# Graph network on one core: who makes the turned one-hots of the edge sort

## What was changed

The turned one-hots (123 x 1024, f32, from f16 rows) were one comparison on DVE. They now are two operations on ACT: the square of (row − number), then Relu(1 − that), which is 1 where they are equal and 0 elsewhere. ACT does it for step k+1 after its two copies of step k. A new semaphore orders the two operations and lets the queue of SyncE (SP) overwrite the rows only once ACT has read them.

```diff
+    minus_row = sb("minus_row_number", [P, 1])
...
+            st.add(dve.tensor_scalar(minus_row[:, :], row_no[:, :], -1.0, None, ALU.mult))
...
                     sp.wait_ge(s_row_free, k + 1)
+                    sp.wait_ge(s_square, k + 1)
...
                 dve.wait_ge(s_row[half], filled * 64)
                 dve.wait_ge(s_gat, k + 1)
-                dve.tensor_scalar(turned[0:ROWS, half, :], rows_both[0:ROWS, half, :], row_no[0:ROWS, :], None,
-                                  ALU.is_equal).then_inc(s_turned, 1)
                 st.add(alike(same[:, half, :, :], rows[:, half, 0, :], hi16, k))
...
         def _(act):
+            act.sem_inc(s_square, 2)
+
+            def turn(k, half, filled):
+                act.wait_ge(s_row[half], filled * 64)
+                act.wait_ge(s_gat, k + 1)
+                act.activation(turned[0:ROWS, half, :], rows_both[0:ROWS, half, :], ACT.Square,
+                               bias=minus_row[0:ROWS, :]).then_inc(s_square, 1)
+                act.wait_ge(s_square, k + 3)
+                act.activation(turned[0:ROWS, half, :], turned[0:ROWS, half, :], ACT.Relu, bias=g.onecol[0:ROWS, :],
+                               scale=-1.0).then_inc(s_turned, 1)
+
...
                 act.activation(stage[:, r, :, :], row_of[:, ds(k * STEP, STEP), :], ACT.Copy).then_inc(s_stage, 1)
-
+                if follows:
+                    turn(i * DEEP + (r + 1), (r + 1) % 2, i * (DEEP // 2) + ((r + 1) // 2 + 1))
+
+            turn(0, 0, 1)
             all_steps(act, step)
```

More of the change, by code:

```diff
@@ L618, in sort_edges @@
     s_row, s_row_free = [sem(f"s_hi_rows{h}") for h in range(2)], sem("s_hi_rows_free")
-    s_turned = sem("s_hots_turned")
+    s_turned, s_square = sem("s_hots_turned"), sem("s_hots_squared")
     s_hots, s_table, s_cnt, s_gat = (sem(n) for n in ("s_hots_s", "s_start_table", "s_counted", "s_places"))
```

## The computation

```python
def reference(x, src, dst, edge_attr_3, edge_weight1, ...weights):   # 6250 nodes x 32, 200000 edges
    edge_index = jnp.stack([src, dst])
    h = jnp.maximum(_layernorm(x), 0.0)
    x = x + _L0_gnn_ref(h, edge_index, edge_attr_3, ...)    # three spline convolutions
    h = jnp.maximum(_layernorm(x), 0.0)
    x = x + _L1_gnn_ref(h, edge_weight1, edge_index, ...)   # two scatter-adds, a small network
    return x

def spline_conv(x, row, col, basis, idx, W, b):
    ...
    msg = jnp.einsum('es,eso->eo', basis, gathered)
    out = jax.ops.segment_sum(msg, row, num_segments=N)     # sums by the edge's source node
    ...
```

## The kernel as it stood

| what | value |
|---|---|
| time, median of 3 runs | 11381.2 us (11368.77 to 11395.85) |
| the profiled execution | 11384.67 us, its span 11382.9 us |
| busy over the span | PE 73%, DVE 70%, POOL 60%, ACT 38% |
| indirect DMAs of the sort | 1568, from 574.0 to 2886.6 us |
| busy in 2200 to 2700 us of the span | PE 304.74, DVE 356.26, ACT 47.32, POOL 396.90 us |
| granted PE clock there | 0.50 |

### Its profile

The page is one execution under the profiler, slowest core; times in us unless marked ns, Lnnn a source line. Parts: engine busy times, 40 slices in busy tenths (PEclk is TensorE's granted clock), DMA queues, the critical chain, the costliest instruction groups (busy, mean ns, idle before and its releaser), DMA issues. The chain is left out here.

```text
span 11382.9 us, 410865 instructions
## 1 busy us (share of the span) xinstructions
PE 8353.5 (73%) x149059; PEld 7491.2 (66%) x149060; DVE 7968.5 (70%) x18151; ACT 4364.7 (38%) x11249; POOL 6876.5 (60%) x6842
## 2 busy tenths in 40 slices
PE   7666666666574656666679959898897788888888
PEld 6565555665463555555568847777776688888886
DVE  5577776776574444444458848888887788888887
ACT  0000000000353333333346624444444566666664
POOL 0277777777334777777777717777775333333343
PEclk6555555555555777787789969999999677777777
DMA  1033333332102333333332212222221344444433
GB/s 39 17 74 67 67 67 67 67 68 61 25 9 62 111 111 111 111 112 112 112 104 80 79 29 62 62 61 62 62 63 51 109 128 126 128 125 128 126 129 95
DMA packets 825176, 932.53 MB, mean 82 GB/s; under 512 B 336619, under 2 KB 581923, under 8 KB 824589
## 3 DMA queue, kind: packets, MB, share of 16 engines
q1 hardware_dynamic: 641290, 726.84, 23.0%
q0 software_dynamic: 183808, 204.63, 7.3%
HBM read 610.68 MB, written 134.61 MB: 65 GB/s over the span
## 5 line engine op out<-in xcount | busy, mean ns | idle before, releaser
L765 POOL DMA_INDIRECT edges_by_rank<-rank_stage,rank_idx x1568 | 1836.3, 1171 | 505.6 <-issue 476.7
L1427 POOL DMA_INDIRECT c_near_ranked<-h_rows,c_idx x1568 | 1673.6, 1067 | 477.7 <-issue 477.4
L1552 ACT ACTIVATE c_products<-c_pa 125x512 f32<-125x512 f32 x2368 | 1222.7, 603 | 1801.9 <-PE c_pa L1596 1780.0
L1879 POOL DMA_INDIRECT edges_b<-c_send_rows,c_send_idx x1184 | 1310.8, 1107 | 396.2 <-issue 355.2
L1596 PE MATMUL c_pa<-c_near_apart,c_basis 32*125 32x128 f32 x18944 | 744.3, 294 | 1018.3 <-DVE c_near_apart L1515 916.3
L289 PE MATMUL acc_s<-hot_col,hot_row 128*123 128x78 f16 x3136 | 757.2, 410 | 969.7 <-ACT start_table L721 856.5
L2527 PE MATMUL acc_mi_mo<-msg,hot_e 128*128 128x32 bf16 x11328 | 1386.1, 191 | 107.0 <-DVE hot_e L2406 92.4
L1596 PEld LDWEIGHTS c_pa<-c_near_apart,c_basis 32*125 32x125 f32 x18944 | 637.4, 195 | 1137.9 <-issue 1137.9
L289 PEld LDWEIGHTS acc_s<-hot_col,hot_row 128*123 128x123 f16 x3136 | 718.9, 320 | 1004.3 <-issue 870.4
L2527 PE MATMUL acc_mi_mo<-msg_rest,hot_e 128*128 128x32 bf16 x11328 | 1360.0, 183 | 0.0
L2527 PE MATMUL acc_mi_mo<-msg_low,hot_e 128*128 128x32 bf16 x11328 | 1359.7, 182 | 0.0
(11 more groups left out here) (402 smaller groups left out, 21057.1 us busy)
## 6 DMA issues: line engine op xcount, KB each, us to landing
own_d<-hparts SPq DMA_DIRECT2D x1888, 96.0 KB
rows<-local_rows SPq DMA_DIRECT2D x472, 256.0 KB, 4.0
hi_rows_in<-hi_rows SPq DMA_DIRECT2D x392, 256.0 KB
c_dst_rows_in<-dst_rows SPq DMA_DIRECT2D x148, 512.0 KB
near_by_rank<-c_near_ranked SPq DMA_DIRECT2D x98, 768.0 KB
rows_both<-hi_rows SPq DMA_DIRECT2D x196, 196.0 KB
near_h<-c_near_h SPq DMA_DIRECT2D x74, 512.0 KB
c_near<-near_h SPq DMA_DIRECT2D x148, 256.0 KB
```

What stands on the lines that cost most here:

```text
L765: pool.indirect_dma_start(g.ranked, bass.IndirectOffsetOnAxis(idx[:, r, q:q + 1], 0), stage[:, r, q, :], None, bounds_check=last_rank, oob ...
L1427: pool.indirect_dma_start(near[:, b, q, :], None, g.h1_rows, bass.IndirectOffsetOnAxis(idx[:, b, q:q + 1], 0), bounds_check=last_node, oob ...
L1552: last = act.activation(by_round[:, half, r, rnd], pa[0:K3, r, 0:TR * P].rearrange("p (f e) -> p f e", f=width), ACT.Copy)
L1879: pool.indirect_dma_start(g.edges_b, bass.IndirectOffsetOnAxis(sending.idx[:, n, q:q + 1], 0), sending.rows[:, n, q, :], None, bounds_chec ...
```

## Timing with the edit

New time over old: 0.9875, so faster.

The kernel after takes 11242.2 us (median of 6 runs, 11233.3 to 11247.3) against 11382.6 us before (6 runs): a ratio of 0.9875, 95% interval 0.9863 to 0.9888, or 140 us less. The prediction was 11345 us with a range of 11280 to 11400.

The account below looks back on a forecast made before the run. POOL's indirect DMAs, 2342 us for 196 steps, were taken to set the pace; 0.2 us a step less stretch gave 39 us, less some 3 us for a slower first step: 11381 − 36 = 11345 us, range 11280 to 11400 us.

Parts of the forecast that it names:

- paced by POOL: In the sort's scatter, POOL's indirect DMAs set the pace: 11.95 us a step, only 29 us of waiting, at the start.
- the 2.3 us that ACT adds ahead of PE's gather: ACT's two operations, an estimated 2.2 us a step, delay PE and DVE some 2 us, absorbed by the queue of finished steps.
- POOL's own stretched operations: POOL's indirect DMAs average 1171 ns against 972 ns for half of them: 1.6 us a step of stretch, the part that can move.
- The step that failed: POOL's stretch beside DVE's f16 work, shared by DVE time: 0.7 of 6 us times 1.6 us, 0.2 us a step, 39 us.
- The strongest way to a slower kernel: One-hots' new phase holds one more POOL operation every second step: 0.1 us net, 11401 us; slower by over 0.2%: 0.14.
- The small term: At the start, a slower first step takes some 3 us from the 39 us gain.

## Review

### Why the prediction was wrong: the direction and the place were right, the size was not

**What was right.** The sort's scatter, 8 indirect DMAs a step that POOL issues, is paced by POOL, and after the start no wait for another engine lengthens it. The idle time before POOL's indirect DMAs hardly changed (505.6 to 504.4 us). The index store of DVE for the 81st step ended some 34 us before POOL needed it in the kernel before and about 29 us in the kernel after, so the 2.3 us that ACT adds ahead of PE's gather were absorbed, as the prediction said. It also said that all of the gain must come from POOL's own stretched operations, and they shrank by 144.1 us where the kernel gained 140.4.

**The step that failed.** POOL's operations take 0.97 us when nothing holds them, and in the kernel before they took 1.6 us a step more than that, their stretch. The prediction shared this out by the length of the DVE work beside it: 0.75 of some 6 us, so 0.2 us a step, or 39 us. The comparison's own hold was indeed 0.18 us a step. But the stretch isn't proportional to DVE's time. It depends on where in DVE's row of f16 one-hot operations, here called products and the first two 1.22 us each, a POOL operation starts, and the comparison right ahead of them set that. An operation that began during the comparison was let go at its end and finished 0.84 us later. After 0.30 us of issue the next one then started 1.23 us after the first product, just past that product's end, and was held for the whole second product: 1.97 us in place of 0.97. The operation after it then fell into the last two products and took 1.4 or 2.0 us. That happened in 109 of 193 steps before, which lost 1.97 us each against 1.16 us in the others, and in 3 of 192 after. A step lost 0.75 us less in the mean after the change: 0.18 us is the comparison's own hold and 0.57 us the better places, 0.53 of it from those 109 steps.

**The main cause, shown from both sides.** The gain of 140 us is the release of POOL from the comparison that stood right ahead of DVE's f16 one-hots, one quarter of it the comparison's own hold and three quarters the bad place that it gave POOL's next operation. With the same comparison put back on DVE at that spot, its result read by nobody and ACT still doing the work, the kernel took 11385 us, as before. With it moved between the products and the sums of the picking, it took 11278 us: 36 us for the hold of 0.21 us a step. And with DVE's comparison kept as it was and a sum of 0.26 us put behind it, which moved the one-hots by 0.18 us, the kernel took 11236 us (ratio to before 0.9884, 0.9864 to 0.9904; the change has 0.9875): with more DVE work, the whole gain of the change.

**The strongest way to a slower kernel** was another phase of the one-hots against POOL's operations, priced at 0.3 us more a step. The mechanism was the right one, but it was put only on the side of the loss; the prediction didn't ask whether the phase of the kernel before was itself a bad one. The trace of before could have told: two POOL operations of 1.97 and 2.01 us stood in the very step whose comparison was read off as 1.25 us.

**What the change owes to chance.** The kernel after doesn't fix POOL's place against the one-hots. It happens to fall well in nearly all steps (0.87 us of stretch). Before, POOL's first start behind the start of the first product fell at two places alone, 1.2 to 1.3 us (109 steps) and 0.5 to 0.6 us (84 steps); after, it falls anywhere from 0.0 to 1.1 us, short of the bad place. With a sum of 0.50 us in the comparison's place, which holds nothing, the kernel took 11275 us with 1.04 us a step, so at least some 33 of the 140 us, a part of those three quarters, rest on where DVE's starts happen to fall now. What keeps them there was not tried.

**The small term.** 3 us were taken off for a slower first step. POOL waited 28.7 us at the start before and 27.2 us after, so it wasn't there.

The Trainium skill, "SBUF — State Buffer", § Who interferes with whom, says that a `tensor_scalar` in a two-port form blocks GpSimd for its whole length, and that a `tensor_tensor` with two inputs in SBUF contends with GpSimd's reads, but infers that descriptor generation isn't hit by it. The trace agrees with the first (POOL operations end 0.84 or 0.13 us after the comparison's end), though no run shows in which form the comparison ran. It differs on the last: f16 `tensor_tensor` products with two SBUF inputs stretch these indirect DMAs from 0.97 to 1.97 us. One with an input in PSUM (`chosen`) does not: the POOL operation that started 0.59 us after it, at 1501.12 us, took 0.97 us, and so did all 153 that began beside the picking's two products of this kind.

### What to carry to other kernels

Where GpSimd issues indirect DMAs beside a busy Vector engine, don't price a Vector instruction by its length: look in the timeline at where the next GpSimd operation starts after it, and which instruction it then runs into. A short instruction that holds nothing, put between a holding one and the run behind it, can be worth as much as taking the work away (here 0.18 us of delay a step gained 143 us of 11379). Before crediting an offload to the engine that it relieves, put the old instruction back with its result unread, and then move it: the two runs tell the time of the work from its place.

### What the runs showed that was not expected

- A held indirect DMA ends 0.84 us after the DVE instruction that held it, whichever that was (the comparison, a product of 1.22 us or one of 0.56 us). One that had started 0.45 us before the comparison ended 0.13 us after the comparison's end: this fits two points in such an operation at which it can be held, one near its start and one near its end. The f16 products were seen to hold it only near the start: the POOL operation at 1517.85 us ended at 1519.39, inside the second product (1518.47 to 1519.69).
- Not every end of a DVE instruction lets it go. POOL's operation at 1508.79 us, which began during the first of two back-to-back products of 0.69 us, waited for the end of the second (1509.96) and ended at 1510.80. Of the 109 operations of the kernel before that began 0.1 to 0.2 us into the first of the two, 69 took about 2.0 us, as that one did, and 40 about 1.4 us, which fits the end of the first. What decides it stays open.
- The hold goes the other way too. In 44 of the 196 steps of the kernel before, the comparison itself took 0.88 to 0.98 us in place of 0.75: beside a POOL operation that had started 0.5 to 0.6 us before it and took its usual 0.97 us.
- Sums over f32 took less than was taken from the sums of the picking: 336 values 0.50 us and 112 values 0.26 us, where the kernel's own sums over 8 groups in one instruction take 1.07 us for 512 values and 0.34 us for 112.
